# Paced input loads, a last tile in three parts, and an earlier change from TensorE transposes to DMA transposes

### What is the reference?

```python
def reference(x, w_gate, w_up, w_down):           # x: (8, 2048, 1024) float32
    xn = layernorm(x)                             # over the last axis
    logp = log_softmax(xn); p = exp(logp)
    kl = sum(p * logp, -1)[:, :, None] - einsum('bid,bjd->bij', p, logp)
    attn = softmax(-kl, axis=-1)
    a = einsum('bij,bjd->bid', attn, xn)
    g = einsum('bsd,hd->bsh', xn, w_gate / 127)   # integer weights, 3072 hidden
    u = einsum('bsd,hd->bsh', xn, w_up / 127)
    return x + a + einsum('bsh,dh->bsd', silu(g) * u, w_down / 127)
```

### Which lines change?

Three edits. SyncE issues the load of tile t only once that of tile t - 2 has landed. `EARLY` goes from 8 to 6, so that tiles 6 and 7 are transposed by DMA and no longer by TensorE. The last tile of the last down projection is computed, accumulated and stored in three column ranges (512, 256, 256), in PSUM banks 6, 7 and 0.

```diff
-EARLY = 8
+LAST = [(0, 512, 6), (512, 256, 7), (768, 256, 0)]
+EARLY = 6
...
             for t in range(1, NT):
+                if t == 2:
+                    sy.wait_ge(s_x0[1], 16)
+                elif t > 2:
+                    sy.wait_ge(s_x[t - 2], 16)
                 sy.dma_start(out=xs(t), in_=x_r[:, t, :]).then_inc(s_x[t], 16)
...
-            for tt in range(NT):
+            for tt in range(NT - 1):
                 sy.wait_ge(s_acc, (NBLK - 1) * NT + tt + 1)
                 sy.dma_start(out=o_r[:, tt, :], in_=xs(tt)).then_inc(s_out, 16)
-            sy.wait_ge(s_out, NT * 16)
+            for i, (c0, n, _bk) in enumerate(LAST):
+                sy.wait_ge(s_acc, NBLK * NT + i)
+                sy.dma_start(out=o_r[:, NT - 1, c0:c0 + n],
+                             in_=xs(NT - 1)[:, c0:c0 + n]).then_inc(s_out, 16)
+            sy.wait_ge(s_out, (NT - 1 + len(LAST)) * 16)
...
+                if (b, tt) == (NBLK - 1, NT - 1):
+                    for i, (c0, n, bk) in enumerate(LAST):
+                        if i == 2:
+                            te.wait_ge(s_acc, b * NT + tt - 2)
+                        for hcb in range(HBLK):
+                            ins = te.matmul(bank(bk, n),
+                                            hact_sl(hcb, tt * 128, 128),
+                                            wd_sl(b, hcb, c0, n),
+                                            start=(hcb == 0),
+                                            stop=(hcb == HBLK - 1))
+                        ins.then_inc(s_m5, 1)
+                    return
...
-                for tt in range(NT):
+                for tt in range(NT - 1 if b == NBLK - 1 else NT):
...
+            for i, (c0, n, bk) in enumerate(LAST):
+                v.wait_ge(s_m5, NBLK * NT + i)
+                v.scalar_tensor_tensor(
+                    out=xs(NT - 1)[:, c0:c0 + n], in0=bank(bk, n),
+                    scalar=S127SQ, in1=xs(NT - 1)[:, c0:c0 + n],
+                    op0=ALU.mult, op1=ALU.add).then_inc(s_acc, 1)
```

### Where does the old version spend its time?

How to read it: one execution, slowest core, us unless ns; L and a number is a source line. 1 busy time by engine, 2 the same in 40 slices (tenths; PEclk the granted TensorE clock), 3 DMA queues, 4 the chain that set the end, 5 groups by cost and what they waited for, 6 DMA issues and landing times.

```text
span 751.7 us, 9374 instructions; the slowest of 8 cores (750.0 to 751.7 us)
## 1 busy us (share of the span) xinstructions
PE 732.3 (97%) x3784; PEld 366.8 (49%) x3784; DVE 244.7 (33%) x298; ACT 131.2 (17%) x212; POOL 29.6 (4%) x39
## 2 busy tenths in 40 slices
PE   3999999999999999999999999999999999999997
PEld 2664564664666544444444444444444444444443
DVE  5763020020022111551137211641147112731155
ACT  5886104103100111001110111001110111001100
POOL 2331000000000100000000000000000000000000
PEclk9999999999999999999999999999999999999999
DMA  8586000000510580631025300730043300000046
GB/s 252 198 107 119 2 1 0 1 1 1 85 28 1 86 139 0 99 41 30 1 35 78 56 1 1 112 51 7 1 65 47 57 0 1 0 2 0 1 167 280
DMA packets 24314, 40.48 MB, mean 54 GB/s; under 512 B 17728, under 2 KB 17728, under 8 KB 21968
## 3 DMA queue, kind: packets, MB, share of 16 engines
q0 software_dynamic: 2624, 18.91, 16.7%
q1 hardware_dynamic: 21648, 20.98, 10.0%
HBM read 46.17 MB, written 8.39 MB: 73 GB/s over the span
## 4 chain that ended last, share of the span: by engine, by line
PE 97%; DMA 1%; DVE 1%; issue 0%; POOL 0%; SPq 0%; DVEq 0%; POOLq 0%
PE ps L415 22%; PE ps L378 22%; PE ps L392 22%; PE ps L327 15%; PE ps L355 5%; PE ps L353 5%; PE ps L351 5%; DMA x_sb<-x 1%; PE ps L309 0%; PE ps L299 0%; POOL xntok L266 0%; DVE st_bn L534 0%; DVE x_sb L622 0%; DVE st_bn L538 0%; SPq L240 0%
## 5 line engine op out<-in xcount | busy, mean ns | idle before, releaser
L378 PE MATMUL ps<-xnT,pT_gu 128*128 128x512 bf16 x768 | 173.6, 379 | 0.0
L392 PE MATMUL ps<-xnT,pT_gu 128*128 128x512 bf16 x768 | 173.6, 379 | 0.0
L415 PE MATMUL ps<-ex_hd 128*128 128x512 bf16 x768 | 166.7, 379 | 0.0
L616 DVE TENSOR_TENSOR ex_hd<-scr,ps 128x1024 bf16<-128x1024 f32 x48 | 58.6, 1221 | 279.9 <-ACT scr L524 279.9
L622 DVE SCALAR_TENSOR_TENSOR x_sb<-ps,x_sb 128x1024 f32<-128x1024 f32 x96 | 117.0, 1224 | 41.8 <-PE ps L415 41.8
L524 ACT ACTIVATE scr<-ps 128x1024 f32<-128x1024 f32 x48 | 49.2, 1024 | 413.4 <-PE ps L392 413.4
L415 PEld LDWEIGHTS ps<-ex_hd 128*128 128x128 bf16 x768 | 75.1, 98 | 90.6
L392 PEld LDWEIGHTS ps<-xnT,pT_gu 128*128 128x128 bf16 x768 | 75.1, 98 | 90.6
L378 PEld LDWEIGHTS ps<-xnT,pT_gu 128*128 128x128 bf16 x768 | 75.2, 98 | 90.5
L327 PE MATMUL ps<-pT_gu,xnT 128*128 128x512 bf16 (+1 forms) x584 | 113.4, 355 | 0.0
L327 PEld LDWEIGHTS ps<-pT_gu,xnT 128*128 128x128 bf16 x584 | 57.1, 98 | 53.0
(11 more groups left out here) (30 smaller groups left out, 126.1 us busy)
## 6 DMA issues: line engine op xcount, KB each, us to landing
o<-x_sb SPq DMA_DIRECT2D x16, 512.0 KB, 2.9
x_sb<-x SPq DMA_DIRECT2D x15, 512.0 KB, 14.0
pT_gu<-wg POOLq DMA_DIRECT2D x6, 1024.0 KB, 10.6
pT_gu<-wu POOLq DMA_DIRECT2D x6, 1024.0 KB, 16.5
ex_hd<-wd POOLq DMA_DIRECT2D x6, 1024.0 KB, 10.6
x_sb<-x SPq DMA_DIRECT2D x2, 256.0 KB, 2.9
xnT<-xntok SPq DMA_TRANSPOSE x8, 3.3
pT_gu<-ptile SPq DMA_TRANSPOSE x8, 3.3
```

The lines of the kernel that those rows point to most:

```text
L378: te.matmul(gate[:, q * 512:(q + 1) * 512], wg_sl(b, dc, hcb), xnT_sl(dc, th * 1024 + q * 512, 512), start=(dc == 0), stop=(dc == NDC - 1))
L392: ins = te.matmul(up[:, q * 512:(q + 1) * 512], wu_sl(b, dc, hcb), xnT_sl(dc, th * 1024 + q * 512, 512), start=(dc == 0), stop=(dc == NDC ...
L415: ins = te.matmul(out[:, q * 512:(q + 1) * 512], hact_sl(hcb, tt * 128, 128), wd_sl(b, hcb, q * 512, 512), start=(hcb == 0), stop=(hcb == ...
L616: v.tensor_tensor(out=hact_sl(hcb, th * 1024, 1024), in0=e32_sl(idx), in1=unit2((2 * idx + 1) % 4), op=ALU.mult).then_inc(s_hact, 1)
```

### How fast was the old version?

| | |
|---|---|
| median of three runs | 752.77 us (752.42 to 752.78) |
| the profiled execution's own time | 753.25 us |
| its span, slowest core | 751.7 us (cores 750.0 to 751.7) |
| PE busy | 732.3 us, 97% |
| DVE, ACT, POOL busy | 244.7, 131.2, 29.6 us |
| granted TensorE clock, mean | 0.999 to 1.000 on every core |

### What did the forecast say?

TensorE was taken to bound the kernel, with no idle time from about 24 us on. Load 2.65 + crossbar 1.8 - wait 0.4 + tail 0.8 + last store 0.2 = 5.05 us saved, so 747.7 us, range 746.2 to 750.6.

### What happened to the run time?

The edit cost 1.0% of the run time.

The changed kernel takes 760.44 us (median of five runs, 759.73 to 760.84) against 752.78 us before in the same series: ratio 1.0101, 95% interval 1.0091 to 1.0112. It is slower by 7.7 us. The forecast was 747.7 us.

What follows compares the result with a forecast made beforehand.

Steps and rivals of the forecast that it cites:

- path to a slower kernel: Waits in SyncE's order hold back loads and transposes of tiles 6 and 7; TensorE stalls some 7 us: 754.8 us; slower, 0.05.
- 0.4 us for the wait: Charge for TensorE waiting on the tile 6 transpose, forecast to land at 33.3 to 35 us and wanted about 34.
- 3.65 us of gains at the start and the end: Forecast savings: 2.65 us from an earlier tile 1 load, 0.8 and 0.2 us behind the last matmul.
- later loads, two per lap of about 4 us: Paced x loads after tile 1 keep ahead of a tile per 3.2 us; SyncE has issued them by about 30 us.
- the transpose would land 3.3 us after its issue: Crossbar transpose of tile 6, reached by SyncE at about 30 us, lands at 33.3 to 35 us.
- load term: At the start, tile 1 lands near 2.9 us after issue, not 7.38; producers and TensorE's saturation come 2.65 us earlier.
- crossbar term: Four groups of eight transposes leave saturated TensorE, 0.45 us each, saving 1.8 us; ScalarE and VectorE lose their evacuations.
- tail term: Behind the last matmul, VectorE's work falls from 1.22 to about 0.4 us, saving 0.8; last store may land 0.2 sooner.
- VectorE's 0.8 us: Behind the last matmul, saving from a 256-column last piece taking about 0.4 us where VectorE worked 1.22.

### Why was the prediction wrong?

It named the path to a slower kernel (waits in SyncE's order hold back the transposes of tiles 6 and 7 until TensorE stands still some 7 us, 754.8 us), gave a slower kernel a chance of one in twenty, and charged 0.4 us for the wait in its sum. That term is where it failed; two of its gains were not there either. The stall of that path was right in size. The kernel still came out 5.6 us above its 754.8 us, because that figure held no slower clock (about 2 us) and counted 3.65 us of gains at the start and the end that were all but absent.

**The main cause.** The crossbar transpose of tile 6 came late for TensorE, which stood still 6.9 us in the mean of the eight cores (8.7 on the slowest), and then ran at 1.2 GHz, on the slowest core until 49 to 50 us. With the pacing taken out and all else of the change kept, no core waited and the kernel took 750.86 us instead of 760.44. With the wait filled by 34 useless matmuls the clock stayed at 2.4 GHz and it took 758.45 us. So of the 9.6 us that the pacing cost here, about 2 us are the clock and the other 7.6 the wait itself, in whose place the filled kernel has 7.5 us of useless work.

**The step that failed: "later loads, two per lap of about 4 us", so that SyncE is through its loads at about 30 us.** A lap took 5.1 us (seven laps from 1.99 to 37.9 us on the slowest core), and SyncE reached the first transpose at 38.4 us, 8.7 us after its input stood. That is 8.4 us later than the forecast 30 us, and the seven laps, each 1.1 us longer than forecast, make up 8 of them. No row stood behind the 4 us; the one transfer time that the forecast used was the 2.9 us of a store of 512 KB. A load of x with one other in flight took 4.8 us in the median. With all loads queued the DMA engines of the slowest core moved 290 to 346 GB/s in windows of four us from 8 to 28 us and were through x at about 30 us; with two in flight they moved 154 to 252 GB/s in such windows from 8 to 36 us. The loads did keep ahead of the engines that use them, as forecast: GpSimd had the normalised tile 6 at 29.66 us, 1.0 us earlier than on the slowest core before.

**Also wrong: that the transpose would land 3.3 us after its issue.** On the slowest core it took 5.7 us, with the last load in flight, and the one behind it 5.2 (TensorE asked for the first at 36.0 us, where the forecast had about 34); on all eight cores these two took 4.8 to 5.9 us. With all loads issued at once, and landed by about 30 us, the four transposes of tiles 6 and 7 took 3.0 to 3.4 us on every core. With these four moved up between the paced loads they took 3.1 to 9.2 us, and the kernel was still slower than before (756.6 us against 752.75). So the loss has two parts that both come from loads that end late: the transposes are issued late, and most of them are slow while loads run. On the slowest core, had the transpose landed in 3.3 us, TensorE would have begun at about 42.3 us and waited some 6.3 us instead of 8.7, an estimate from these rows; the kernel's time was not divided that way by a run.

**The load term, 2.65 us: nearly nothing.** The forecast was that with the pacing the load of tile 1 lands near 2.9 us after its issue, before VectorE asks for it. The kernel before with the pacing alone took 752.52 us against 752.75, which is no measurable difference. On its slowest core that load took 7.11 us, against 7.38 before, and VectorE waited 2.73 us for it, against 2.71. So the other fourteen loads in the queue were not what made it slow there. The edit leaves three transfers in flight at that time and not two, the load of tile 1 and the two halves of tile 0, which are issued just ahead of it; whether they are the cause was not tested.

The wait is also not the same on all cores. Before, four cores waited 2.7 to 3.2 us for tile 1 and four 0.25 to 1.0 us; core 4 shows the least:

```profile
7.92 0.69 DVE L534 BATCH_NORM_STATS2 st_bn<-x_sb 128x6 f32<-128x512 f32 x1 [0.25 <-DMA x_sb<-x]
```

The eight cores began the second tile at 7.9 to 9.7 us (mean 9.0) before, and at 7.9 to 9.5 us (mean 8.4) in the changed kernel, where core 7 still waited 3.02 us. With the pacing alone the mean was 8.4 too, and the first attention matmul started 0.4 us earlier than before (80.2 against 80.7 us, mean of eight cores). That is what the term was worth in the traces, and it is too little to show in the kernel's time.

**The crossbar term, 1.8 us: about right.** With the pacing out, the first attention matmul began 2.2 us earlier than before (78.5 against 80.7 us, mean of eight cores), and the kernel was 1.9 us faster; no run had this edit without the three-part last tile. TensorE sheds its four groups of transposes, and ScalarE and VectorE follow.

**The tail term, 1.0 us: nothing.** VectorE's last piece did shrink from 1.22 to 0.41 us. But from TensorE's last matmul to the end of the core's span it takes 4.4 us (mean of eight cores) against 4.5 before, and 4.8 with the pacing out. No run had the three-part tile alone, so this is read from the traces. The timeline from 754.6 us has the reason:

```profile
754.35 1.34 DVE L653 SCALAR_TENSOR_TENSOR x_sb<-ps,x_sb 128x512 f32<-128x512 f32 x3
755.10 1.72 SPq L269 DMA_DIRECT2D o<-x_sb  x3
```

Three issues now stand in a row on SyncE and take 1.72 us; the last begins at 756.22 us, 1.37 us behind the last matmul (754.85). Before, the one issue began 1.39 us behind it (746.66):

```profile
748.05 0.33 SPq L258 DMA_DIRECT2D o<-x_sb  x1
```

The small pieces took 0.59 and 0.62 us to issue, and they land no sooner: 2.7 us, as the store of 512 KB does.

```profile
o<-x_sb SPq DMA_DIRECT2D x15, 512.0 KB, 2.7
...
o<-x_sb SPq DMA_DIRECT2D x1, 256.0 KB, 2.7
o<-x_sb SPq DMA_DIRECT2D x2, 128.0 KB, 2.7
```

The sum by what was measured: the wait and the clock cost 9.6 us against the kernel with the pacing out, which was itself 1.9 us faster than before: +7.7 us.

### What carries over to other kernels?

Before loads are held back, look at what stands behind them in the issuing engine's program and when that is wanted. Here paced loads were harmless at `EARLY` = 8 and cost 9.6 us at `EARLY` = 6, and pacing only the loads of tiles 2 and 3 gave the same as pacing none. Before a delay goes into a sum, it is worth asking what shows that the change removes it: here the wait for tile 1 was 2.7 us on the slowest core without the pacing and 2.7 us with it. It is also worth checking on the other cores, as it was 0.25 us on one of them. A saving behind the last matmul counts only once the store's issue and its landing are followed to the end: VectorE's 0.8 us were taken up by two more issues, all but 0.1 us.

### What did the runs show of the hardware?

A crossbar transpose of a 128x1024 bf16 tile (256 KB) landed 3.2 to 3.3 us after its issue in the median. The first two of the changed kernel, with loads of x in flight, took 4.8 to 5.9 us on the eight cores, and those moved up between the paced loads 3.1 to 9.2 us. Loads of x are not the only thing that slows one: in the kernel before, after the last load of x had landed, single transposes took up to 7.1 us (issued at 50.7 us on core 6). The Trainium skill, in "Advanced Engine Details and Errata", section X-Bar Transpose (TRN2), says that transpose DMAs on this chip are as fast as regular ones. Undisturbed that is near what the traces show (3.1 us, where stores took 2.7 us); in the kernel with the four moved up, from 28 to 47 us, the transposes took 5.8 to 6.2 us in the median and the loads, of twice the size, 6.1 us. What slows them there was not taken apart.

Two loads in flight do not fill the DMA engines: two of 512 KB in a lap of 5.1 us are some 204 GB/s, against 290 to 346 GB/s with all queued. Stores of 128, 256 and 512 KB landed alike, 2.7 us after issue. The Trainium skill, in "DMA: Bandwidth & Descriptors", section Anatomy of one DMA, gives for DMAs that GpSimd issues a fixed part of about 2 us that does not grow with the size, and a part that does. These were issued by SyncE: the equal times agree with a large fixed part, and a part that grows is not seen between 128 and 512 KB.

On the slowest core of the changed kernel TensorE was idle from 35.99 us. The granted clock was 1.00 (2.4 GHz) in the window from 38 to 39 us, 0.75 in the next, and 0.50 (1.2 GHz) from 40 us on. Matmuls ran from 44.65 us; the clock was 0.50 until 49 us, 0.63 in the window to 50 us, and 1.00 behind it. It cost about 2 us by the run with the wait filled.
